# The shared expert of a fused attention and mixture-of-experts kernel in 5.5 blocks of columns instead of 6

### What is the reference?

```python
B, S, H = (4, 128, 256)
E, K, I, SI = (16, 4, 176, 704)
def _silu_mul(gu, inter):
    return jax.nn.silu(gu[:, :inter]) * gu[:, inter:]
...
shared = _silu_mul(x @ shared_gate_up.T, SI) @ shared_down.T
shared = shared * jax.nn.sigmoid(x @ shared_gate_vec.T)
```

### What was edited?

The zero padding of the inner width is left out of the sixth block. Its 64 gate and 64 up columns form one block of 128, so that one pair of matmuls gives both: gate in partitions 0 to 63, up in 64 to 127. ScalarE brings the four tiles into two halves of the partitions: even tiles in 0 to 63, odd tiles in 64 to 127, with 256 columns each. It takes four operations of 64 x 256 for that, where there were two of 128 x 512. The product is 128 x 256 instead of 128 x 512. The sixth down matmul of a tile contracts 64 rows, of one half or the other, and those of tiles 2 and 3 are put behind the other down matmuls of both. The weights come in seven transfers instead of two, the last 64 down rows twice.

```diff
+SF = SI // P
+ST = SI - SF * P
...
-        ws_gu = sb("ws_gu", [P, KC, 2, SM * P])
+        ws_gu = sb("ws_gu", [P, KC, 2, SF * P])
+        ws_gu_tail = sb("ws_gu_tail", [P, KC, 2, ST])
...
-            sp.dma_start(ws_gu[:, :, :, :], shared_gu.rearrange("(k p) s n -> p k s n", p=P)).then_inc(ws_in, 16)
-            sp.dma_start(ws_d[:, :, :], shared_d.rearrange("(m p) n -> p m n", p=P)).then_inc(ws_in, 16)
+            shared_cols = shared_gu.rearrange("(k p) s n -> p k s n", p=P)
+            for k in range(KC):
+                sp.dma_start(ws_gu[:, k, :, :], shared_cols[:, k, :, 0:SF * P]).then_inc(ws_in, 16)
+                sp.dma_start(ws_gu_tail[:, k, :, :], shared_cols[:, k, :, SF * P:SI]).then_inc(ws_in, 16)
+            sp.dma_start(ws_d[:, 0:SF, :], shared_d[0:SF * P, :].rearrange("(m p) n -> p m n", p=P)).then_inc(ws_in, 16)
+            for i in range(2):
+                sp.dma_start(ws_d[ST * i:ST * (i + 1), SF, :], shared_d[SF * P:SI, :]).then_inc(ws_in, 16)
...
-                act.activation(s_silu[m % 2][:, :], bank[2 * (m % 2)], ACT.Silu)
-                act.copy(s_up[m % 2][:, :], bank[2 * (m % 2) + 1]).then_inc(s_silu_done, 1)
+                if m < SF:
+                    act.activation(s_silu[m % 2][:, :], bank[2 * (m % 2)], ACT.Silu)
+                    act.copy(s_up[m % 2][:, :], bank[2 * (m % 2) + 1]).then_inc(s_silu_done, 1)
+                else:
+                    tail = bank[2 * (m % 2)].rearrange("p (i j t) -> p i j t", j=2, t=P)
+                    for j in range(2):
+                        rows = slice(ST * j, ST * (j + 1))
+                        act.activation(s_silu[m % 2][rows, 0:2 * P].rearrange("p (i t) -> p i t", t=P), tail[0:ST, :, j, :], ACT.Silu)
+                        last = act.copy(s_up[m % 2][rows, 0:2 * P].rearrange("p (i t) -> p i t", t=P), tail[ST:2 * ST, :, j, :])
+                    last.then_inc(s_silu_done, 1)
...
-                pool.tensor_tensor(s_hid[:, m, :], s_silu[m % 2][:, :], s_up[m % 2][:, :], ALU.mult).then_inc(s_hid_done, 1)
+                n = 4 * P if m < SF else 2 * P
+                pool.tensor_tensor(s_hid[:, m, 0:n], s_silu[m % 2][:, 0:n], s_up[m % 2][:, 0:n], ALU.mult).then_inc(s_hid_done, 1)
...
+                if m == SF:
+                    for k in range(KC):
+                        last = pe.matmul(bank[2 * (m % 2)], ws_gu_tail[:, k, :, :].rearrange("p s n -> p (s n)"), h2T[:, k, q * 512:(q + 1) * 512],
+                                         start=(k == 0), stop=(k == KC - 1))
+                    last.then_inc(s_gu_ready, 1)
+                    return
...
-                    pe.wait_ge(ws_in, 16 * 2)
+                    pe.wait_ge(ws_in, 16 * 7)
...
-            def shared_down(q, t, parts):
-                for m in parts:
-                    last = pe.matmul(down_bank(q, t), s_hid[:, m, t * P:(t + 1) * P], ws_d[:, m, :],
-                                     start=(m == 0), stop=(m == SM - 1))
-                if parts[-1] == SM - 1:
-                    last.then_inc(s_y_ready, 1)
+            def shared_down(q, t):
+                for m in range(SF):
+                    pe.matmul(down_bank(q, t), s_hid[:, m, t * P:(t + 1) * P], ws_d[:, m, :], start=(m == 0), stop=False)
+
+            def shared_down_tail(q, t):
+                rows = slice(ST * (t % 2), ST * (t % 2 + 1))
+                pe.matmul(down_bank(q, t), s_hid[rows, SF, t // 2 * P:(t // 2 + 1) * P], ws_d[rows, SF, :],
+                          start=False, stop=True).then_inc(s_y_ready, 1)
...
-                    shared_down(q, t, range(SM - 1))
+                    shared_down(q, t)
                 pe.wait_ge(s_hid_done, (q + 1) * SM)
                 for t in range(2):
-                    shared_down(q, t, [SM - 1])
+                    shared_down_tail(q, t)
                 for t in range(2, SHARED_T):
...
-                    shared_down(q, t, range(SM))
+                    shared_down(q, t)
+                for t in range(2, SHARED_T):
+                    shared_down_tail(q, t)
```

### What did one profiled run look like?

One profiled execution on the slowest core, in us unless ns is written; L12 is line 12 of the kernel. 1 busy time (PEld: TensorE's weight loads), 2 busy tenths in 40 slices (PEclk: granted clock), 3 DMA queues, 4 the chain that ended last, 5 costly groups with the idle time before them and its releaser, 6 DMA issues.

```text
span 641.9 us, 12570 instructions
## 1 busy us (share of the span) xinstructions
PE 574.0 (89%) x3755; PEld 372.5 (58%) x3756; DVE 314.8 (49%) x868; ACT 195.1 (30%) x512; POOL 411.0 (64%) x690
## 2 busy tenths in 40 slices
PE   4999999999999988988999888888888788899977
PEld 3456756667666554563776555555555555554736
DVE  3575766866766545899222222222221121215998
ACT  1234335244344024222233333332233222322120
POOL 2537576666666853312588888888888788865431
PEclk9999999999999579999999999999999899999998
DMA  9930000000000304600122222222222222315642
GB/s 302 363 106 10 11 8 8 16 8 8 16 8 19 146 17 83 107 1 0 33 82 79 79 82 82 82 82 82 77 78 82 74 82 77 78 67 190 242 149 74
DMA packets 28785, 51.17 MB, mean 80 GB/s; under 512 B 5643, under 2 KB 20891, under 8 KB 28635
## 3 DMA queue, kind: packets, MB, share of 16 engines
q0 software_dynamic: 9888, 29.11, 14.2%
q1 hardware_dynamic: 17211, 19.12, 10.0%
q10 hardware_dynamic: 1664, 2.65, 1.2%
HBM read 36.32 MB, written 14.55 MB: 79 GB/s over the span
## 4 chain that ended last, share of the span: by engine, by line
PE 47%; POOL 25%; issue 13%; DVE 9%; ACT 2%; DMA 2%; POOLq 1%; SPq 0%; DVEq 0%; ACTq 0%
POOL xg L669 9%; POOL y_rows L676 7%; PE score_bank L1050 7%; PE a_bank L1110 5%; PE score_bank L1341 4%; PE score_bank L1069 3%; PE a_bank L1294 3%; PE g_bank L1098 2%; DVE blk_hot L950 2%; POOL idx L666 2%; PE v_bank L1116 2%; POOL sidx L673 2%; POOL settle_to L321 2%; DVE row_hot L949 2%; PE g_bank L1294 2%
## 5 line engine op out<-in xcount | busy, mean ns | idle before, releaser
L1341 PE MATMUL score_bank<-w_gu,xeT 128*128 x316 | 114.3, 485 | 30.2 <-ACT xeT L531 18.5
L978 DVE TENSOR_TENSOR hid<-sg,score_bank 128x176 f32<-128x176 f32 x79 | 26.7, 337 | 205.7 <-ACT sg L535 205.7
L1341 PEld LDWEIGHTS score_bank<-w_gu,xeT 128*128 128x128 f32 x316 | 54.1, 191 | 62.9 <-issue 46.2
L669 POOL DMA_INDIRECT xg<-h_rows,idx x79 | 79.8, 1010 | 14.3 <-issue 14.0
L676 POOL DMA_INDIRECT y_rows<-ys,sidx x79 | 79.9, 1011 | 12.6 <-issue 12.6
L1050 PE MATMUL score_bank<-h2T,ws_gu 128*128 128x512 f32 x192 | 85.6, 599 | 0.0
L597 POOL TENSOR_TENSOR rms<-ss_eps,half_neg 128x16 f32<-128x16 f32 x16 | 49.6, 3098 | 38.6 <-DVE ss_eps L800 38.6
L659 POOL TENSOR_TENSOR s_hid<-s_silu,s_up 128x512 f32<-128x512 f32 x24 | 32.6, 1362 | 47.6 <-ACT s_up L524 47.5
L1050 PEld LDWEIGHTS score_bank<-h2T,ws_gu 128*128 128x128 f32 x192 | 36.5, 193 | 41.1 <-issue 40.7
L535 ACT ACTIVATE sg<-score_bank 128x176 f32<-128x176 f32 x79 | 25.1, 318 | 103.3 <-PE score_bank L1341 103.3
L321 POOL TENSOR_TENSOR settle_to<-settle_from 1x1 f32<-1x1 f32 x174 | 32.4, 186 | 26.2 <-DMA norm_col<-in_norm_w 8.0
(11 more groups left out here) (217 smaller groups left out, 1070.9 us busy)
## 6 DMA issues: line engine op xcount, KB each, us to landing
y<-y_rows POOLq DMA_DIRECT2D x16, 512.0 KB, 4.4
w_gu<-in_expert_gu SPq DMA_DIRECT2D x1, 5632.0 KB
w_d<-in_expert_d SPq DMA_DIRECT2D x1, 2816.0 KB
h_rows<-h SPq DMA_DIRECT2D x16, 128.0 KB, 1.7
out_rows<-result SPq DMA_DIRECT2D x16, 128.0 KB, 1.7
probs_all<-in_wmod ACTq DMA_DIRECT2D x1, 1536.0 KB, 6.6
ws_gu<-in_shared_gu SPq DMA_DIRECT2D x1, 1536.0 KB, 6.3
xg<-h_rows,idx POOLq DMA_INDIRECT x79, 2.8
```

The source lines that it names most:

```text
L669: pool.indirect_dma_start(xg[u][:, :], None, h2_rows, bass.IndirectOffsetOnAxis(ap=idx[u][:, 0:1], axis=0)).then_inc(gathered[u], 16)
L1341: last = pe.matmul(bank[2 + (u + 1) % 2][:, 0:2 * I_E], xeT[(u + 1) % 2][:, k, :], w_gu_flat[:, bass.ds(e * (KC * 2 * I_E) + k * 2 * I_E, ...
```

### How fast was the old version?

| | before |
|---|---|
| time, median of 3 runs | 643.65 us (641.69 to 645.26) |
| profiled execution: span from first to last instruction | 641.9 us (its time is not listed apart from the three runs) |
| TensorE matmul busy | 574.0 us (89%) |
| VectorE busy | 314.8 us (49%) |
| GpSimd busy | 411.0 us (64%) |
| ScalarE busy | 195.1 us (30%) |
| gate and up matmuls (L1050), 192 records | 85.6 us busy |
| product (L659), 24 instructions | 32.6 us busy, 1362 ns each |

### What was predicted before the run?

VectorE was taken to set the pace in most of both stages, GpSimd's transfers in the routed jobs. Gains 1.2 + 0.7 - 0.3 = 1.6 us, rounded up to 1.9, gave 641.8 us, range 638.6 to 644.8.

### Did it help?

The kernel needs nearly the same time, 0.46% more.

The changed kernel takes 646.44 us (median of 6 runs, 645.15 to 647.75) against 643.56 us before (6 runs in the same sitting): a ratio of 1.0046 with a 95% interval of 1.0025 to 1.0066, or 2.9 us more. The profiled execution took 646.21 us, with a span of 644.4.

A forecast was written before the change was run, and what follows sets the result against it.

The forecast's parts named there:

- the 6.9 us of TensorE work: Gate and up matmuls: four records fewer a step, 1.72 us each step, 6.9 us in all; little should reach the end.
- the gain of 1.2 us in the early stage: Early stage, steps 0 and 1: step 0's saving gives up to 1.7 us, step 1's almost nothing; counted as 1.2 us.
- VectorE's idle 2 us: Early stage, 20 us from 250 us: VectorE busy 17.96 us; the idle rest may be waits for TensorE.
- the routed jobs are paced by GpSimd's transfers and keep their length: Routed jobs behind the early stage: GpSimd's indirect transfers set their pace, so their length does not change.
- its way to 645.5 us: Late stage: ten more slow records after longer TensorE idling, 1.7 us, plus late tiles and transfers, 1 us each; slower by over 0.5%: 0.07.
- the net of 0.7 us at the end: Late stage: 1.3 us gained from shorter products, some 0.6 us given back by the new order; 0.7 us net gain.
- the 1.3 us for the shorter products: Late stage: a half-sized tail product stops VectorE 0.65 us less, in two steps 1.3 us of VectorE.
- 0.6 us for tiles 2 and 3 being released together: End of late stage: the new order releases both tiles together behind 24 records, giving back some 0.6 us.
- The halves of the rows, for which 0.3 us was added: Tail matmuls in two halves of the rows may overlap; for this the 1.6 us gain was rounded up to 1.9.
- The seven loads, counted at 0.3 us: End of attention: five more transfers may cost 0 to 1 us; 0.3 us was subtracted in the sum.

### Why was the prediction wrong?

The prediction was 641.8 us, 1.9 us faster, in a range of 638.6 to 644.8. Measured were 646.44 us, 2.9 us slower (ratio 1.0046, 1.0025 to 1.0066).

What held: that little of the 6.9 us of TensorE work would reach the end, since VectorE and GpSimd set the pace in both stages. The four records of the sixth block take 1.72 us as counted, the products stop VectorE, and from the fifth gather (GpSimd's load of the rows of a routed job) to VectorE's first addition of expert rows the routed jobs kept their length, 264.6 and 264.8 us.

The step that failed first is the gain of 1.2 us in the early stage. The prediction took VectorE's idle 2 us there for waits on TensorE that step 0's shorter sixth block would cut. Only 1.25 us of it was such a wait, for matmuls that stand ahead of the sixth block and waited for VectorE themselves; after the change it was 1.36 us. The early stage lost instead: from the first one-hot row to the finished token list the kernel took 39.1 us before and 39.5 after. In step 1 the product of the sixth block, which before the change began when VectorE was through, now began beside it, and the one-hot row beside it took 0.81 us instead of 0.27. In the kernel before with less TensorE work alone, where the product kept its full size, such a row took 1.35 us and the stretch 40.0.

The second step that failed, and the largest in the profile, is that the routed jobs are paced by GpSimd's transfers and keep their length; less TensorE work in step 1, ahead of them, was put at almost no gain and at no loss. The fifth gather waits for a transpose that stands behind step 1's down matmuls on TensorE. With the sixth block shortened, TensorE was busy for 0.43 of 2 us before these, and the granted clock was 0.50 (1.2 of 2.4 GHz) as they began; ten records took 3.88 us instead of 2.20, and the stretch from the first to the fifth gather grew from 9.4 to 11.3 us. Of four profiled executions without these matmuls in step 1, three show ten such records in 3.4 to 3.9 us and one in 2.20; all seven with them, or with as many put back, show 2.20. The prediction had slow records behind a longer idle only in the last step, as its way to 645.5 us; there ten took 4.35 us instead of 3.82, and the next ten 2.16 as before. The Trainium skill, TensorE: Matmul & The Clock Gate, in its part on the clock gate, has the array at half rate when idle and at full rate when busy; at this place the rows agree, with 0.50 behind the idle time and 1.00 in the same window before the change, but in attention's last step the clock was 0.50 with TensorE busy for all of 5 us.

The third is the net of 0.7 us at the end. The last stretch, from VectorE's first addition of expert rows, took 58.9 us instead of 57.4. Of the 1.3 us for the shorter products VectorE gained 0.45, counted at tile 0's shared result, which it added 48.88 us behind its first addition, instead of 49.33; but then it waited 2.43 us for TensorE, where it had waited 0.47. The prediction gave back 0.6 us for tiles 2 and 3 being released together. It was 1.5: tile 3 was added 55.35 us behind the first addition, instead of 53.82, because TensorE's last matmul ended 0.2 us later and VectorE then had two tiles to add, 1.32 us apart, where only tile 3 had been left. The halves of the rows, for which 0.3 us was added in the hope that they overlap, brought nothing: the last two tiles took 5.20 us of TensorE, and 5.19 before. The Trainium skill, TensorEngine Tiling (Array Packing), in the section on tiling modes, says that independent tiles run in parallel and that a change of the tiling mode drains the engine. The rows fit both: the two tiles' records start together (at 638.75 and 638.76), and a 64-row matmul without a partner made its tile 0.39 us longer, 2.98 instead of 2.59. That the drain is the reason for the 0.39 us no run here shows by itself.

The main cause of the measured time, as the two profiled executions show it, is that the removed matmuls lay off the path and what their removal and the new order moved lay on it: from the first one-hot row on, the change lost 4.0 us, 1.9 of them between the first and the fifth gather, where the clock was at half, 1.5 in the last stretch, where tiles 2 and 3 came late, and 0.4 where a product stopped VectorE. (These executions lie 2.5 us apart, since the one after the change reached the first one-hot row 1.5 us sooner; that need not be the change's.) Each part costs time by itself. Taking as many gate and up matmuls out of the unchanged kernel, with nothing else of the change, made it 3.5 us slower in all four steps (ratio 1.0059, 1.0039 to 1.0078) and 2.4 us slower in step 1 alone (1.0027, 1.0010 to 1.0044). The new order of the sixth down matmuls alone cost the unchanged kernel 0.9 us (1.0020, 1.0004 to 1.0036), and 64 rows alone, in the old order, 1.8 us (1.0027, 1.0009 to 1.0044). In the changed kernel order and rows belong together: the order pairs the 64-row matmuls so that they cost nothing on TensorE, and makes VectorE wait for it. With the old order put back in its last step, it took 646.37 us, no less.

What stays open is the share of each in the 2.9 us. The costs do not add up, and no part put back cures the changed kernel. With the removed TensorE work put back in all four steps its mean clock was 0.975, near the 0.976 of the kernel before, but it took 646.22 us: in its trace the gathers stood right again, 9.6 us apart, the product still ran beside VectorE (39.5 us to the token list), and the last stretch was longer still, 59.4 us. With that work and the old order both put back it took 645.65 us, 2.0 us more than the kernel before; that the 64-row matmuls, which cost 1.8 us alone, are this rest is likely but not shown. The seven loads, counted at 0.3 us, show no cost: from the start to the first one-hot row six executions with them took 269.0 to 270.9 us, and five with two loads 268.7 to 270.5. ScalarE's four operations were not run by themselves.

### What carries over to other kernels?

Before work is taken off an engine that does not set the pace, ask what starts earlier then, what it will run beside, and how long the engine stands idle before the next piece of work that does lie on the path. Take the work out of the unchanged kernel alone, even if its output is then another: that shows whether the saving is worth having. Then put it back into the changed kernel: if that brings nothing, as here, the removal is not the whole cause. When a new layout needs a new order, price the later release of the first result by the engine that waits for it.

### What did the runs show of the hardware that was not expected?

TensorE's clock was at half while its matmul records filled the time: from 215 to 220 us of the kernel before it was busy for all 5.00 us at a granted clock of 0.50, in attention's last step. The clock had fallen from 208 to 212 us, where TensorE was busy for 2.37 of 4 us.

```profile
215.00:220.00 5.00, 5.00 (x64) 3.22 (x67) 2.68 (x8) 0.38 (x1) 4.58 (x6) 0.50 0.02 6
```

Where the clock falls differs between executions of like code. Ten down records of the last step took 3.82 us behind 4.74 us of idle time in the kernel before. In the changed kernel with one spare pair of matmuls in step 1 and three put into that wait they took 4.61 us behind 3.45 us of idle time, so there the filling did not keep the clock up; that was the slowest of 12 runs, and the mean clock over them was 0.979, against 0.971 without the three pairs.

The time of one and the same kernel goes with its mean granted clock: of the 87 runs of the kernel before, the 22 at 0.979 have a median of 642.4 us, and the five at 0.970 one of 645.8. The six of the changed kernel lie at 0.969 to 0.974.
